# Layer 2 of a graph network on one core: one gather of rows and scores for two passes, and penalties from stored one-hots

### What is the reference?

```python
x_proj = (x @ lin_W.T).reshape(n, 4, 64)
s_src = einsum('nhd,hd->nh', x_proj, att_src)
s_dst = einsum('nhd,hd->nh', x_proj, att_dst)
att = s_src[src] + s_dst[dst] + einsum('ehd,hd->eh', e_proj, att_edge)
att = where(att >= 0, att, 0.2 * att)
seg_max = segment_max(att, dst)
exps = exp(att - seg_max[dst])
denom = segment_sum(exps, dst)
alpha = exps / (denom[dst] + 1e-12)
out = segment_sum(x_proj[src] * alpha[:, :, None], dst) + bias
```

### Which lines change?

The two tables become one, of 260 floats a node. The maxima gather this whole row into three buffers, and SyncE stores each gathered group in DRAM. The penalties are no longer made on VectorE by a comparison for each tile: SyncE loads the stored one-hots of a group, and ACT turns all eight tiles of them into penalties in one operation. The sums load the stored groups with one plain DMA each, beside their one-hots, and GpSimd does nothing there.

```diff
-        s_g = [ph.pool_dma_sem(f"g{i}") for i in range(2)]
-        G = ph.ring("G", 2, [128, B * NH])
-        pen = ph.ring("pen", 4, [128, P])
+        s_g = [ph.pool_dma_sem(f"g{i}") for i in range(3)]
+        s_kept = ph.sems_of("kept", 3)
+        G = ph.ring("G", 3, [128, B * R2])
+        OH = ph.ring("OH", 3, [128, B * P])
...
+                def load(g):
+                    if g >= 3:
+                        sp.wait_ge(s_msk, B * (g - 2))
+                        sp.wait_ge(s_top, 3 * B * (g - 2))
+                    sp.dma_start(OH[g % 3][:], onehots[g]).then_inc(s_oh[g % 3], 16)
+
+                load(0)
+                load(1)
+                for g in range(NG):
+                    sp.wait_ge(s_g[g % 3], 16 * B * (g // 3 + 1))
+                    sp.dma_start(gathered[g], G[g % 3][:]).then_inc(s_kept[g % 3], 16)
+                    if g + 2 < NG:
+                        load(g + 2)
...
-                    if g >= 2:
-                        pool.wait_ge(s_u, g - 1)
+                    if g >= 3:
+                        pool.wait_ge(s_u, g - 2)
+                        pool.wait_ge(s_kept[g % 3], 16 * (g // 3))
...
-                        pool.indirect_dma_start(out=G[g % 2][:, t * NH:(t + 1) * NH], out_offset=None, in_=tscore,
+                        pool.indirect_dma_start(out=G[g % 3][:, t * R2:(t + 1) * R2], out_offset=None, in_=table,
...
+                def penalties(g):
+                    act.wait_ge(s_oh[g % 3], 16 * (g // 3 + 1))
+                    act.activation(OH[g % 3][:], OH[g % 3][:], ACT.Copy, scale=BIG, bias=-BIG).then_inc(s_pen, 1)
+
+                penalties(0)
                 for k in range(NT):
+                    if k % B == 4 and k // B + 1 < NG:
+                        penalties(k // B + 1)
...
-                def penalty(k):
-                    if k >= 4:
-                        v.wait_ge(s_msk, k - 3)
-                        v.wait_ge(s_top, 3 * (k - 3))
-                    v.tensor_scalar(pen[k % 4][:], C["nodes"][:], hdr[:, k * HB + DL1:k * HB + DL1 + 1], -BIG,
-                                    ALU.not_equal, ALU.mult).then_inc(s_pen, 1)
...
-        s_g = [ph.pool_dma_sem(f"g{i}") for i in range(3)]
+        s_g = ph.sems_of("g", 3)
...
-        G = ph.ring("G", 3, [128, B * D])
+        G = ph.ring("G", 3, [128, B * R2])
...
                     sp.dma_start(OH[g % 4][:], onehots[g]).then_inc(s_oh[g % 4], 16)
-
-            @block.gpsimd
-            def _(pool):
-                for g in range(NG):
                     if g >= 3:
-                        pool.wait_ge(s_wa, B * (g - 2))
-                        pool.wait_ge(s_wd, g - 2)
-                    pool.nop(nofuse=True)
-                    for t in range(B):
-                        k = g * B + t
-                        pool.indirect_dma_start(out=G[g % 3][:, t * D:(t + 1) * D], out_offset=None, in_=table,
...
+                        sp.wait_ge(s_wa, B * (g - 2))
+                        sp.wait_ge(s_wd, g - 2)
+                    sp.dma_start(G[g % 3][:], kept[g]).then_inc(s_g[g % 3], 16)
...
-        project(nc, C, X, rstd, nbias, w=W, F=F2, out=tab, store=[(table, 0), (tscore, D)],
+        project(nc, C, X, rstd, nbias, w=W, F=F2, out=tab, store=[(table, 0)],
```

More of the change, by code:

```diff
@@ L2081 @@
 F2 = 264
+R2 = D + NH
 S2 = NH * HD + NH
@@ L2119, in _, with gnn2_maxima @@
                 v.wait_ge(s_ev, KD)
-def gnn2_maxima(nc, C, hdr, blk_i, tscore, sorted_rows, eat, U, smax):
+def gnn2_maxima(nc, C, hdr, blk_i, table, gathered, sorted_rows, onehots, eat, U, smax):
     B = 8
@@ L2127, in gnn2_maxima @@
     PIECE = 40
-    AHEAD = 3
     MW = NH * P
@@ L2131, in gnn2_maxima @@
     with Phase(nc, "max2") as ph:
-        s_eat = ph.sems_of("eat", NT // PIECE)
+        s_eat, s_oh = ph.sems_of("eat", NT // PIECE), ph.sems_of("oh", 3)
         s_low, s_pen, s_u, s_msk, s_top, s_tr, s_red, s_max = (
             ph.sem(n) for n in ("low", "pen", "u", "msk", "top", "tr", "red", "max"))
-        s_g = [ph.pool_dma_sem(f"g{i}") for i in range(2)]
-        G = ph.ring("G", 2, [128, B * NH])
-        pen = ph.ring("pen", 4, [128, P])
+        s_g = [ph.pool_dma_sem(f"g{i}") for i in range(3)]
+        s_kept = ph.sems_of("kept", 3)
+        G = ph.ring("G", 3, [128, B * R2])
+        OH = ph.ring("OH", 3, [128, B * P])
         msk = ph.ring("msk", 4, [128, HA * P])
@@ L2142, in gnn2_maxima, with penalty @@
         rows = sorted_rows.rearrange("(t p) c -> p t c", p=LANES)
+        def penalty(k):
+            return OH[k // B % 3][:, k % B * P:(k % B + 1) * P]
         with nc.Block() as block:
@@ L2150, in _ @@
                                  rows[:, a:a + PIECE, EAT:EAT + NH]).then_inc(s_eat[q], 16)
+                def load(g):
[10 more added lines that the diff above has]
+                        load(g + 2)
                 for q in range(NT // PIECE):
                     sp.wait_ge(s_eat[q], 16)
+                for i in range(3):
+                    sp.wait_ge(s_kept[i], 16 * ((NG + 2 - i) // 3))
             @block.gpsimd
@@ L2161, in _ @@
                         k = g * B + t
-                        pool.indirect_dma_start(out=G[g % 2][:, t * NH:(t + 1) * NH], out_offset=None, in_=tscore,
+                        pool.indirect_dma_start(out=G[g % 3][:, t * R2:(t + 1) * R2], out_offset=None, in_=table,
                                                 in_offset=bass.IndirectOffsetOnAxis(
                                                     ap=hdr[:, k * HB + SRC:k * HB + SRC + 1].bitcast(I32), axis=0)
-                                                ).then_inc(s_g[g % 2], 16)
+                                                ).then_inc(s_g[g % 3], 16)
             @block.scalar
             def _(act):
+                def penalties(g):
+                    act.wait_ge(s_oh[g % 3], 16 * (g // 3 + 1))
+                    act.activation(OH[g % 3][:], OH[g % 3][:], ACT.Copy, scale=BIG, bias=-BIG).then_inc(s_pen, 1)
+                penalties(0)
                 for k in range(NT):
+                    if k % B == 4 and k // B + 1 < NG:
+                        penalties(k // B + 1)
                     act.wait_ge(s_u, k // B + 1)
-                    act.wait_ge(s_pen, k + 1)
+                    act.wait_ge(s_pen, k // B + 1)
                     if k >= 4:
@@ L2174, in _ @@
                     for h in range(HA):
-                        last = act.activation(msk[k % 4][:, h * P:(h + 1) * P], pen[k % 4][:], ACT.Identity,
+                        last = act.activation(msk[k % 4][:, h * P:(h + 1) * P], penalty(k), ACT.Identity,
                                               bias=U[:, k * NH + h:k * NH + h + 1])
@@ L2197, in scores @@
                         v.wait_ge(s_eat[g * B // PIECE], 16)
-                    v.wait_ge(s_g[g % 2], 16 * B * (g // 2 + 1))
-                    v.tensor_tensor(U[:, g * B * NH:(g + 1) * B * NH], G[g % 2][:], eat[:, g * B * NH:(g + 1) * B * NH],
+                    v.wait_ge(s_g[g % 3], 16 * B * (g // 3 + 1))
+                    v.tensor_tensor(U[:, g * B * NH:(g + 1) * B * NH].rearrange("p (t h) -> p t h", h=NH),
+                                    G[g % 3][:].rearrange("p (t w) -> p t w", w=R2)[:, :, D:R2],
+                                    eat[:, g * B * NH:(g + 1) * B * NH].rearrange("p (t h) -> p t h", h=NH),
                                     ALU.add).then_inc(s_u, 1)
-                def penalty(k):
-                    if k >= 4:
-                        v.wait_ge(s_msk, k - 3)
-                        v.wait_ge(s_top, 3 * (k - 3))
-                    v.tensor_scalar(pen[k % 4][:], C["nodes"][:], hdr[:, k * HB + DL1:k * HB + DL1 + 1], -BIG,
-                                    ALU.not_equal, ALU.mult).then_inc(s_pen, 1)
                 def largest(k, b):
                     v.wait_ge(s_u, k // B + 1)
-                    v.wait_ge(s_pen, k + 1)
+                    v.wait_ge(s_pen, k // B + 1)
                     if k:
@@ L2215, in largest @@
                         a = large[:, ds(b * MW + h * P, P)]
-                        v.scalar_tensor_tensor(a, pen[k % 4][:], U[:, k * NH + h:k * NH + h + 1], a, ALU.add,
+                        v.scalar_tensor_tensor(a, penalty(k), U[:, k * NH + h:k * NH + h + 1], a, ALU.add,
                                                ALU.max).then_inc(s_top, 1)
@@ L2223, in _ @@
                 scores(0)
-                for k in range(AHEAD):
-                    penalty(k)
                 for g in range(NG):
@@ L2229, in _ @@
                         k = g * B + t
-                        if k + AHEAD < NT:
-                            penalty(k + AHEAD)
                         if t == 4 and g + 1 < NG:
@@ L2295, in _, with gnn2_sum @@
                 act.activation(own[:], own[:], ACT.Exp).then_inc(s_e, 1)
-def gnn2_sum(nc, C, hdr, blk_i, table, onehots, U, sd, acc):
+def gnn2_sum(nc, C, hdr, blk_i, kept, onehots, U, sd, acc):
     B = 8
@@ L2318, in gathered @@
         def gathered(g):
```

(34 more changed lines are left out.)

### What does the profiler show before the change?

One profiled execution on the slowest core, in us unless ns is written; L12 is line 12 of the kernel. 1 busy time (PEld: TensorE's weight loads), 2 busy tenths in 40 slices (PEclk: granted clock), 3 DMA queues, 4 the chain that ended last, 5 costly groups with the idle time before them and its releaser, 6 DMA issues. The chain is left out here.

```text
span 7417.1 us, 77235 instructions
## 1 busy us (share of the span) xinstructions
PE 4288.0 (58%) x16520; PEld 2981.9 (40%) x16521; DVE 3885.5 (52%) x9082; ACT 2449.0 (33%) x7319; POOL 3396.3 (46%) x3234
## 2 busy tenths in 40 slices
PE   1002766293688588866994000377599956666366
PEld 1001443252444344444663000366477734454234
DVE  7123777204666666543112788766621147776752
ACT  1002555111344244422331455333333324444121
POOL 4777776102477377600113677577500008886000
PEclk8555666596899799957996555688789968888677
DMA  3104222221466455521002200255400015555000
GB/s 108 36 20 45 51 51 38 68 84 48 145 209 210 109 158 160 150 74 55 30 30 51 17 2 2 65 151 151 100 18 8 9 49 192 196 190 168 6 3 21
DMA packets 450797, 608.01 MB, mean 82 GB/s; under 512 B 263755, under 2 KB 338438, under 8 KB 436375
## 3 DMA queue, kind: packets, MB, share of 16 engines
q0 software_dynamic: 146816, 293.58, 15.3%
q1 hardware_dynamic: 303641, 310.81, 13.4%
HBM read 464.58 MB, written 139.39 MB: 81 GB/s over the span
## 5 line engine op out<-in xcount | busy, mean ns | idle before, releaser
L1190 POOL DMA_INDIRECT conv_G<-table,hdr x880 | 833.2, 947 | 511.4 <-POOLq L62 224.1
L2805 POOL DMA_INDIRECT sum_G<-table,hdr x440 | 600.7, 1365 | 909.0 <-POOLq L62 775.2
L1314 PE MATMUL conv_pS<-conv_G,conv_OH 128*125 128x256 f32 x1760 | 553.3, 418 | 261.9 <-issue 154.1
L1264 DVE TENSOR_TENSOR g_acc<-conv_pS,g_acc 125x256 f32 x880 | 371.8, 423 | 415.0 <-PE conv_pS L1314 410.7
L1217 ACT ACTIVATE conv_G<-conv_G,hdr 128x256 f32<-128x256 f32 x880 | 418.2, 503 | 419.0 <-DMA conv_G<-table,hdr 415.8
L2162 POOL DMA_INDIRECT max_G<-tscore,hdr x440 | 439.6, 999 | 229.3 <-issue 135.9
L823 POOL DMA_INDIRECT att_G<-table,hdr x440 | 475.1, 1080 | 144.7 <-issue 138.7
L2348 POOL DMA_INDIRECT sum_G<-table,hdr x440 | 437.5, 994 | 193.6 <-issue 133.1
L499 POOL DMA_INDIRECT sorted_rows<-front_pay,front_sl x416 | 416.4, 1001 | 209.2 <-issue 126.5
L1314 PEld LDWEIGHTS conv_pS<-conv_G,conv_OH 128*125 128x125 f32 x1760 | 293.1, 193 | 519.6 <-issue 303.3
L2834 PE MATMUL sum_pS<-sum_M,sum_OH 128*125 128x256 f32 x880 | 312.2, 440 | 287.3 <-DVE g_acc L2883 265.4
(11 more groups left out here) (535 smaller groups left out, 10297.4 us busy)
## 6 DMA issues: line engine op xcount, KB each, us to landing
paths<-conv_TP SPq DMA_DIRECT2D x55, 1024.0 KB, 4.7
sum_TW<-paths SPq DMA_DIRECT2D x55, 1024.0 KB, 6.1
sum_OH<-onehots SPq DMA_DIRECT2D x110, 500.0 KB, 3.6
onehots<-conv_OH SPq DMA_DIRECT2D x55, 500.0 KB
exp_w<-in_L_ffn_w SPq DMA_DIRECT2D x16, 1024.0 KB
f_W<-in_L_ffn_W SPq DMA_DIRECT2D x16, 1024.0 KB, 9.4
conv_G<-table,hdr POOLq DMA_INDIRECT x880, 2.9
sum_G<-table,hdr POOLq DMA_INDIRECT x880, 3.7
```

The source lines that it names most:

```text
L1190: pool.indirect_dma_start(out=G[u][:], out_offset=None, in_=table, in_offset=bass.IndirectOffsetOnAxis(ap=hdr[:, k * HB + SRC:k * HB + SRC ...
L1264: v.tensor_tensor(a, pS[k % RP][0:P, 0:D], a, ALU.add).then_inc(s_acc, 1)
L1314: pe.matmul(pS[k % RP][0:P, 0:D], OH[g % 2][:, u * P:(u + 1) * P], G[u][:], start=True, stop=True).then_inc(s_mm, 1)
L2805: pool.indirect_dma_start(out=G[g % 3][:, t * GW:t * GW + D], out_offset=None, in_=table, in_offset=bass.IndirectOffsetOnAxis(ap=hdr[:, k ...
```

### How long did it take before?

| | |
|---|---|
| median of 3 runs | 7406.46 us |
| profiled execution, its own time | 7418.86 us |
| its span | 7417.1 us |
| mean granted clock of TensorE | 0.766 |
| busy: PE, DVE, ACT, POOL | 4288.0, 3885.5, 2449.0, 3396.3 us |
| gathers of the maxima, first to last start | 4103.9 to 4689.0 us |
| gathers of the sums, first to last start | 4749.9 to 5320.1 us |

### What did the forecast say?

The prediction took GpSimd to bound both maxima and sums. About +5 us for the maxima, -103 us for the sums and perhaps -2 us for shorter stores made about -100 us: 7306 us, range 7265 to 7350.

### Did it help?

Change in run time: -1.5%.

The changed kernel takes 7287.53 us (median of 4 runs, 7269.87 to 7307.81) against 7405.6 us for the kernel before (median of 4 runs). The ratio is 0.9845, with a 95% interval of 0.9814 to 0.9875: 118 us less, between about 93 and 138. In the later comparisons one run of the kernel before (19,446 us) and one with the penalties put back on VectorE (11,849 us) were slow and are left out of the ratios.

The account below looks back on a forecast made before the run.

Parts of the forecast that it names:

- The sums were bound by GpSimd: Sums: gathers take 437.5 + 133.1 = 571 us, ACT waits 348.3 us for their data; dropping all 440 gives -103 us.
- The next limit, PE and VectorE waiting for each other, at 8.5 us a group: Sums after the change: eight tiles take 8.5 us instead of 10.4, PE working 8.0 and VectorE 6.5; 468 us in all.
- GpSimd bounds the maxima, so that moving the penalties uncovers nothing: Maxima: GpSimd still has 575 us to issue, so taking 131.5 us of penalties off VectorE uncovers nothing.
- Net for the maxima +5 us: Maxima: a stall of about 15 us for the first store, against the 10.6 us wait that goes; about +5 us.
- a cost of 15 us and a gain of 10.6: Maxima: GpSimd stalls about 15 us for its first store; its 10.6 us wait for g_U goes.
- The late start behind the loads of the edges' part of the scores: Maxima, SyncE queue: ACT and VectorE start some 25 us late and catch up; GpSimd stalls about 15 us.
- The strongest way to a slower end: Maxima: gather, store and one-hot loads hold up gathers, 1.65 us a tile, +150 us, whole about 7455 us; slower 0.06.

### Why was the prediction right on the whole and wrong in its account of the maxima?

The main cause of the measured 118 us is that the sums no longer gather. With the gathers put back in the sums alone, and all else as changed, the kernel took 7361.23 us against 7287.53, and the stage of the nodes' own edges and the sums took 594.8 us against 507.1 (598.2 before). The profiled executions show 13.6 us more from the maxima and 4.8 us ahead of them, where one table is stored and not two.

The total came nearer than its parts by luck: the sums gave 12 us less than forecast and the maxima 19 us more.

- **The sums were bound by GpSimd: right.** The prediction read 571 us of gathers and ACT's 348.3 us of waiting for them. After the change ACT waits 1.9 us ahead of its weighing. The stage lost 91.1 us of the 103 forecast.
- **The next limit, PE and VectorE waiting for each other, at 8.5 us a group: right in kind, its two terms mis-sized.** From the first to the last addition a group takes 479.0/55 = 8.7 us. The term counted 8.0 us of PE's work and left 0.5 us for waits. PE's work came to 7.3 us a group, at a granted clock of 0.89 and not 0.84, and its wait to 1.4 us. That wait is one: PE spreads the maxima of the next group only after VectorE has copied the turned one-hots, which in VectorE's order stands behind the sum of the seventh tile. The trace of the kernel before had it already, 69.8 us in 55 groups. Turned and copied one tile earlier, the stage took 466.0 us instead of 507.1. VectorE's weighing is not on this loop: with seven eighths of it left out the stage lost 3.8 us, about as much as it varies. Nor is PE's register load the main part: without it the stage lost 12 us.
- **GpSimd bounds the maxima, so that moving the penalties uncovers nothing: wrong.** VectorE bounded them before. Its four kinds of operation add up to 268.3 + 181.5 + 131.5 + 10.4 = 591.7 us, in 596.5 us between its first and last tile; GpSimd's 1.31 us a tile only kept step. With half of GpSimd's gathers left out of the kernel before, the maxima took 634.0 us against 634.6. A count of busy time could not part two engines so near to each other; which one waits for the other more did: the gathers waited for VectorE's scores (10.6 us, 18 times), VectorE for the gathers 4.1 us, twice.
- **Net for the maxima +5 us: it was -13.6 us, from two larger terms.** With the penalties put back on VectorE beside the wide gathers, the stage took 654.5 us. So the wide rows with their stores alone cost 19.9 us, and moving the penalties won back 33.5, where the prediction had a cost of 15 us and a gain of 10.6. The first cost is in the main GpSimd's wait for its first store, 16.5 us there by the trace; what another order of the loads did to it stands below.
- **Why 131.5 us less work gave VectorE only 45.7 us, from 596.5 to 550.8 between its first and last tile.** Each tile's first operation now waits for the end of the tile before it, 109.2 us in all, 0.26 us where the trace shows one, in the place where the comparison of 0.30 us had stood. A tile took 1.36 us and now takes 1.25. The comparison had largely filled a gap that the chain of maxima has anyway; this is read from the traces. VectorE could not have gained much more in any case, as the gathers take 1.25 us a tile too.
- **The late start behind the loads of the edges' part of the scores (eat, eleven pieces on SyncE's queue): right, with a stall of 20.55 us for GpSimd and not 15.** ACT and VectorE began 32 us later, where the prediction had 25, and it was right that they catch up: this was hidden. With the first one-hots ahead of these loads, and the loads spread out, the stall was gone and VectorE began 32 us earlier, but it then waited 14.6 us for gathers, its last tile came 28 us after the last gather in both kernels, and the maxima took 601.1 us instead of 621.0. The gathers lost the same 19.9 us from first to last. In the changed kernel they pace the maxima, with VectorE at the same 1.25 us a tile beside them.
- **The strongest way to a slower end, gathers held up by the store and the one-hots: it did not come.** The stretch moved 265 GB/s at a DMA share of 0.80, close to the 250 GB/s of the estimate. A gather's median time from issue to landing went from 2.4 to 4.1 us, but a gather held GpSimd for 946 ns, less than before.

Why a gather became 51 ns shorter: with the penalties put back on VectorE and the rows still 1,040 bytes wide, its median was 997 ns again, as with 16-byte rows before. The comparison on VectorE costs GpSimd this time, not the row. The Trainium skill, in "SBUF — State Buffer", section "Who interferes with whom", says that a `tensor_scalar` on VectorE can take a port pair that it shares with GpSimd, and that the one that comes second then blocks fully. The trace agrees in that this operation delays a gather, while the others of the stage leave it near 946 ns; that the ports are the cause no run here shows. The delay is 51 ns beside a comparison of 299 ns, so the traces show a small cost and not a whole operation's length.

Left open: how much of the remaining time up to the layer and behind it is the clock alone. The same code there took 30.3 and 9.2 us less in the changed kernel's profiled execution; the granted clock of 0.70 against 0.52 in one stretch of 170 us was read, the rest was not taken apart. Open too is how the 41.1 us of the earlier copy divide between the shorter wait and the higher clock.

### What carries over to other kernels?

A pass that gathers the same rows as an earlier one can read them back with plain loads: 440 gathers at 1.30 us each became 55 loads, after which ACT's waits for data fell from 348.3 to 1.9 us, and the stage fell to its next limit. So look for that limit, and for the one copy or wait that closes its loop, before giving the gain a size. When two engines have nearly the same load in a stage, ask which one waits at the other's ring before calling an operation hidden; and take from an operation's length the gap that it fills, since a chained engine has that gap without it. New loads and stores go at the front of the queue when the first groups need them: here 20 us were lost behind eleven loads of which the first group needed one. The 32 us by which VectorE started late were not a loss of that size, since the gathers paced the stage: count a late start on the engine that sets the pace.

### What did the hardware show that was not expected?

- A gather of 128 rows holds GpSimd for a median of 946 ns and 0.30 us more until the next, for rows of 1,024 and of 1,040 bytes. Beside VectorE's comparison it is 997 ns, for rows of 16 bytes at 2 GB/s of traffic as for rows of 1,040 bytes at 204 GB/s. In these two stages the comparison is the only thing that moved it: at 265 GB/s without it the median is 946 ns.
- SyncE took 39.12 us to issue eleven loads of eat, each of 5,120 pieces of 16 bytes, about 3.6 us each, against 0.32 to 0.43 us for most loads and stores of 500 to 1,040 KB. It is the issue, not only the transfer, that held back what stood behind them in the queue (start us, us, engine, instruction):

```profile
4068.12 39.12 SPq L2154 DMA_DIRECT2D g_eat<-sorted_rows  x11
4107.28 3.40 SPq L2160 DMA_DIRECT2D max_OH<-onehots  x2
4110.72 0.43 SPq L2166 DMA_DIRECT2D gathered<-max_G  x1
```
